# Moving one of six operand loads behind the landing of an adding DMA

### What is the reference?

```python
x = x + layernorm(attn(layernorm(x)))
x = x + layernorm(ffn(layernorm(x)))

def attn(h):                        # per head, scale = 1 / sqrt(32)
    q, k, v = split_head(h @ Wq.T + bq), split_head(h @ Wk.T + bk), split_head(h @ Wv.T + bv)
    probs = softmax(einsum('bhqd,bhkd->bhqk', q, k) * scale)
    return merge(einsum('bhqk,bhkd->bhqd', probs, v)) @ Wo.T + bo

def ffn(h):
    # dense h @ W.T, plus two of eight experts of rank 16, weighted by the gate
    return h @ W.T + lora(h)
```

### What was edited?

Of the six loads of unit u+2 (0 to 2 go to `m_q`, 3 to 5 to `m_k`) number 3 is issued in the second group, behind the landing of unit u's first adding DMA, and no longer in the first group, behind the landing of unit u-1's last one. The first group has then three loads and the second three.

```diff
                     if exists(u + 2):
                         sp.wait_ge(pv_done, ESTEPS * u + LOAD_AFTER)
                         sp.wait_ge(acc_ended, dma_added(u - 1, 1, 6))
-                        mx.load(sp, u + 2, (r + 2) % RING, qk_hi, qk_lo, (0, 1, 2, 3))
+                        mx.load(sp, u + 2, (r + 2) % RING, qk_hi, qk_lo, (0, 1, 2))
                         sp.wait_ge(acc_ended, dma_added(u, 0, 3))
-                        mx.load(sp, u + 2, (r + 2) % RING, qk_hi, qk_lo, (4, 5))
+                        mx.load(sp, u + 2, (r + 2) % RING, qk_hi, qk_lo, (3, 4, 5))
```

### What did one profiled run look like?

One profiled execution on the slowest core, in us unless ns is written; L12 is line 12 of the kernel. 1 busy time (PEld: TensorE's weight loads), 2 busy tenths in 40 slices (PEclk: granted clock), 3 DMA queues, 4 the chain that ended last, 5 costly groups with the idle time before them and its releaser, 6 DMA issues.

```text
span 1438.0 us, 23597 instructions
## 1 busy us (share of the span) xinstructions
PE 1379.5 (96%) x6983; PEld 860.2 (60%) x6983; DVE 999.9 (70%) x1598; ACT 781.5 (54%) x1423; POOL 1029.3 (72%) x496
## 2 busy tenths in 40 slices
PE   6997999989999999999999999999899989999995
PEld 5786888864455545455545554555454358888884
DVE  5543444686777777777777777777675968888784
ACT  4212222105677767777777777777577744444442
POOL 0513433105899989999999999999799148888873
PEclk9998999998999999999999999999999999999998
DMA  8677775638387678777768776876767124444531
GB/s 316 230 192 255 241 254 207 182 141 189 86 182 163 146 173 174 161 156 176 168 156 186 163 159 155 191 161 153 159 151 175 40 75 135 128 124 134 122 103 38
DMA packets 129757, 233.55 MB, mean 162 GB/s; under 512 B 16476, under 2 KB 67348, under 8 KB 122004
## 3 DMA queue, kind: packets, MB, share of 16 engines
q1 hardware_dynamic: 121048, 169.83, 42.0%
q0 software_dynamic: 8640, 62.92, 21.6%
HBM read 109.93 MB, written 59.27 MB: 118 GB/s over the span
## 4 chain that ended last, share of the span: by engine, by line
PE 65%; DVE 3%; DMA 3%; issue 2%; SPq 1%; ACT 1%; POOL 1%; DVEq 0%; ACTq 0%; POOLq 0%
PE a_s L1248 17%; PE a_o L1260 15%; PE m_pm L733 14%; PE a_s L77 9%; PE a_o L77 4%; PE m_pm L77 3%; PE a_s L1284 2%; DMA a_acc_p<-a_probs 2%; DVE a_acc_p L1200 2%; DMA den_d<-a_den 1%; SPq L838 1%; ACT a_probs L1151 1%; DVE m_nmax L748 1%; PE m_pm L1773 1%; DMA s_rec<-rec_d 0%
## 5 line engine op out<-in xcount | busy, mean ns | idle before, releaser
L748 DVE TENSOR_REDUCE m_nmax<-m_pm 128x1 f32<-128x1024 f32 x512 | 602.6, 1217 | 190.8 <-PE m_pm L733 188.6
L1151 ACT ACTIVATE a_probs<-a_s 128x512 f32<-128x512 f32 x960 | 524.6, 598 | 200.1 <-PE a_s L1248 179.0
L1248 PE MATMUL a_s<-m_q,m_k 98*128 98x512 f32 x960 | 370.1, 427 | 9.9 <-ACT a_probs L1151 5.7
L1248 PEld LDWEIGHTS a_s<-m_q,m_k 98*128 98x128 f32 x960 | 181.9, 190 | 248.3 <-ACT a_probs L1151 182.2
L733 PE MATMUL m_pm<-m_k,m_q 96*128 96x512 f32 x1024 | 326.7, 401 | 2.8 <-DVE m_nmax L748 2.7
L1066 POOL TENSOR_TENSOR a_acc_b<-a_acc_b,a_probs 128x2048 f32<-128x2048 f32 x60 | 283.2, 4720 | 4.2 <-ACT a_probs L1151 1.4
L1260 PE MATMUL a_o<-a_probs,a_vs 128*32 128x512 f32 x2048 | 276.0, 611 | 4.2 <-ACT a_probs L1151 4.1
L733 PEld LDWEIGHTS m_pm<-m_k,m_q 96*128 96x128 f32 x1024 | 192.5, 191 | 44.3 <-DVE m_nmax L748 7.0
L1066 POOL TENSOR_TENSOR a_acc_p<-a_probs 128x2048 f32<-128x2048 f32 x30 | 138.6, 4621 | 103.1 <-ACT a_probs L1151 103.1
L1066 POOL TENSOR_TENSOR a_acc_b<-a_probs 128x2048 f32<-128x2048 f32 x30 | 146.3, 4876 | 3.9 <-ACT a_probs L1151 3.4
L1066 POOL TENSOR_TENSOR a_acc_p<-a_acc_p,a_acc_b 128x2048 f32<-128x2048 f32 x30 | 139.3, 4644 | 8.9 <-DMA a_acc_p<-a_probs 8.8
(11 more groups left out here) (145 smaller groups left out, 1949.5 us busy)
## 6 DMA issues: line engine op xcount, KB each, us to landing
a_acc_p<-a_probs POOLq DMA_DIRECT2D x60, 1024.0 KB, 8.8
qk_hi<-q_o_hi SPq DMA_DIRECT2D x64, 256.0 KB, 2.7
qk_lo<-q_o_lo SPq DMA_DIRECT2D x64, 256.0 KB, 2.9
m_q<-qk_hi SPq DMA_DIRECT2D x32, 512.0 KB, 6.5
m_k<-qk_hi SPq DMA_DIRECT2D x32, 512.0 KB, 10.7
v_d<-q_o_v SPq DMA_DIRECT2D x32, 256.0 KB, 2.3
m_q<-qk_lo SPq DMA_DIRECT2D x16, 512.0 KB, 8.8
m_k<-qk_lo SPq DMA_DIRECT2D x16, 512.0 KB, 5.0
```

The costliest lines, as they stand in the source:

```text
L748: self.nc.vector.tensor_reduce(self.nmax[:, r, m:m + 1], self.pm[:, m % 2], AX.X, ALU.max, negate=True).then_inc(self.taken[m % 2], 1)
L1151: nc.scalar.activation(probs[:, (ESTEPS * r + s) % SLOTS, h], score_bank(u, s, h), ACT.Exp, scale=SCALE).then_inc(s_taken, 1)
L1248: nc.tensor.matmul(score_bank(u, s, h), mx.k[r][0:STACK, h, kt * P:(kt + 1) * P], mx.q[r][0:STACK, h, half * QH:(half + 1) * QH], start=Tr ...
```

### How fast was the old version?

| what | value |
|---|---|
| time, median of 3 runs | 1442.27 us (1435.93 to 1443.34) |
| the profiled execution | 1439.83 us, span 1438.0 us |
| busy: PE, DVE, ACT, POOL | 96%, 70%, 54%, 72% of the span |
| adding DMAs (`a_acc_p<-a_probs`) | 60 of 1024 KB, 8.8 us from issue to landing (median) |
| loads `m_q<-qk_hi`, `m_k<-qk_hi` | 32 each of 512 KB, 6.5 and 10.7 us |
| loads `m_q<-qk_lo`, `m_k<-qk_lo` | 16 each of 512 KB, 8.8 and 5.0 us |

### Did it help?

Change in run time: +0.34%.

| | before | with the change |
|---|---|---|
| time, median | 1440.68 us | 1443.68 us |
| lowest to highest | 1435.83 to 1444.78 us | 1440.4 to 1452.45 us |
| ratio | | 1.0034 (95% interval 1.0020 to 1.0048) |
| the profiled execution, its span | 1439.83, 1438.0 us | 1447.85, 1446.0 us |

The kernel is slower by a third of a per cent, and clearly so: 0.2 to 0.5%. The ratio in the table is not that of the two medians, which stand 3.0 us or 0.21% apart. The forecast of 1442.0 us was a little too low and leaned to the wrong side. Nine of the twenty executions with the change took over 1445 us, and none of the twenty before; the profiled one with the change (1447.85 us) is one of these long ones.

What follows compares the result with a forecast made beforehand. The prediction took TensorE to bound the steady units, where the terms sum to 0, and put -0.3 us on the units before them: 1442.0 us against 1442.27 before, range 1436 to 1448 us.

Steps and rivals of the forecast that it cites:

- TensorE bounds the steady units, and the sum for them is 0: Steady attention units: TensorE is busy for all 51.00 us, GpSimd for 49.10, ScalarE for 36.71; the change adds 0 there.
- The first adding DMA lands about 1 us sooner, the second 1.0 us later: Each steady unit: one load fewer ahead of the first adding DMA; the second lands at 730.5 in place of 729.5.
- the 2.2 us between two loads: Second group of loads: one more load lands 2.2 us after the other (7.3 less 5.1), about 1.2 us offset by earlier start.
- GpSimd has 0.4 us to spare, and takes up a wait: Second adding DMA of a steady unit: GpSimd would wait 0.6 us, taken up by its idle 1.03 us before the next half.
- Only GpSimd's chain of additions can pass a late transfer on to TensorE: All units: a moved load costs time only through a late adding DMA, GpSimd's additions and the slots of the exponentials.
- Ahead of the steady units the change returns 0.3 us: One unit before the steady ones loses 0.86 us of TensorE; an earlier first landing may return some: -0.3 us.
- The way to a slower kernel: In 13 units GpSimd waits 1.8 us, recovers 1.03, loses 0.8 us each: some 1453 us; slower by over 0.5%: 0.15.

### Why was the prediction wrong?

**The measured outcome and its main cause.** The kernel became 0.34% slower (interval 0.20 to 0.48%); the medians are 1440.68 and 1443.68 us, 0.21% apart. The forecast was 0.3 us faster. The measured median lies in the forecast range of 1436 to 1448 us, but that range mostly held the spread between executions and says nothing for the mechanism. The main cause is unit 13, the first attention unit that is written out behind the loop. There, at step 8, ScalarE has no instructions to go on with: the profile puts down 5.60 us of idle time ahead of its copy of the outputs to "issue" (nothing of the program's own ended the wait) in the kernel before and 8.28 us with the change. In each of the eleven traces a transfer of the kind "instruction" ends 1.2 to 1.4 us ahead of that copy: at 1030.59 us before and at 1036.53 us with the change. That step falls just behind the second group of loads, the one behind the unit's first adding DMA, and the more loads there are in that group, the longer ScalarE's instructions take from its issue:

| loads in the second group of unit 13 | first of them issued to ScalarE's next instruction | ScalarE's wait | length of unit 13 |
|---|---|---|---|
| 0 (all six ahead) | none | 2.43 us | 53.1 us |
| 2 (change in the loop alone; the group went out as ScalarE ran dry) | 1.9 us | 2.03 us | 52.9 us |
| 2 (kernel before) | 7.5 us | 5.60 us | 57.7 us |
| 2 (reordered, see below: without the change, with it in the loop alone) | 7.6, 7.3 us | 5.84, 5.42 us | 58.4, 58.1 us |
| 2 (reciprocals a step later, no change) | 7.4 us | 5.93 us | 60.2 us |
| 3 (the change) | 10.7 us | 8.28 us | 60.8 us |
| 3 (in unit 13 alone) | 9.6 us | 6.83 us | 61.3 us |
| 3 (the change, reordered) | 10.3 us | 7.86 us | 60.7 us |
| 3 (the change, reciprocals a step later) | 9.7 us | 6.85 us | 60.3 us |
| 4 (in unit 13 alone) | 12.0 us | 7.59 us | 60.2 us |

"Reordered" means that VectorE takes the reciprocals of the unit before a step later and SyncE issues the rows of maxima ahead of the reciprocals' store and the load of v. Where ScalarE waits behind the group, its instructions come 7.3 to 7.6 us behind the issue of two loads, 9.6 to 10.7 of three and 12.0 of four, some 2 to 3 us more for each load of 512 KB. The wait itself grew less, by 0.9 to 2.7 us for the third load and by 2.0 us for a third and a fourth together, because the group also went out earlier: its first load 1.4 to 1.9 us before ScalarE ran dry with two loads, 2.4 to 2.9 us with three and 4.4 us with four. By time, the change in unit 13 alone made the kernel 0.17% slower (interval 0.01 to 0.33%), and with the reordering, in which the loop's part is gone, the kernel with the change in unit 13 too took 1445.58 us, and with the change in the loop alone 1441.97 us. So unit 13 stands for 0.17 to 0.25% of the 0.34%. One pair went the other way: with the reciprocals a step later but the rows of maxima not ahead, which made all units longer, the kernel took 1453.87 us with the change and 1455.05 us without, and unit 13 60.26 and 60.24 us.

The length of the unit is more than the wait: where ScalarE waited 5.4 us or more, TensorE's granted clock fell behind it, and stayed low for some 7 us in the kernel before, 10 us with the change and 14 us with the change in unit 13 alone, which fits the last having the longest unit 13 with a wait of 6.83 us only. Where ScalarE waited 2.03 or 2.43 us, the clock stayed at 1.00 there.

TensorE ran out of work behind ScalarE, and its granted clock went from 1.00 to 0.50, the level of 1.2 GHz. With the change, in slices of 2 us (the clock is the column after the fifth engine's):

```profile
1032.00:1034.00 2.00, 0.00 (x0) 0.00 (x0) 1.17 (x2) 0.00 (x0) 1.76 (x1) 0.79 1.04 221
1034.00:1036.00 2.00, 0.00 (x0) 0.00 (x0) 0.00 (x0) 0.00 (x0) 0.00 (x0) 0.50 1.11 230
1036.00:1038.00 2.00, 0.00 (x0) 0.00 (x0) 0.00 (x0) 0.17 (x1) 0.00 (x0) 0.50 1.05 221
1038.00:1040.00 2.00, 1.03 (x5) 0.49 (x9) 0.00 (x0) 2.00 (x5) 0.00 (x0) 0.50 0.95 200
```

The column behind the clock is the share of the DMA engines: they are full or nearly full throughout. Not all of that is the loads: the second adding DMA, 1 MB, goes out 1.1 us behind the first load of the group and is still under way; from 1036 to 1037 us, when the fetch runs, it moves 0.20 MB and the loads 0.01 MB, and the third load lands at 1039.38 us, behind ScalarE's copy at 1037.83. The runs moved loads only, so they show what one load more does, and not what part of the wait the adding DMA makes.

That fetches of instructions share the way with the data is what the Trainium skill leads one to look for ("Runtime: NRT & Kernel Launch", "Instruction fetch mechanics"): an engine's sequencer fetches its program through a DMA queue of its own while it executes, and a taken branch out of the window makes it wait for a fetch. The trace agrees on the queues (it lists transfers of the kind "instruction" in this stretch, of 0.01 to 0.02 MB). The place is not that of a taken branch: ScalarE runs dry half a unit, some 25 us, behind the first copy of unit 13, in straight code. On the same page the cost of going on in a straight line is called mostly hidden; here it was 2.0 and 2.4 us where next to nothing of the loads stood in the way (with all six ahead they moved 0.01 MB from 1027 to 1030 us) and 5.4 to 8.3 us behind two or three. By "DMA: Bandwidth & Descriptors", "Queues, rings and completion order", a DMA engine takes turns between queues packet by packet, by which a small fetch should pass between the loads; the table above, where the time to the next instruction grows by the loads ahead, goes against a plain reading of that, and what happens inside the queues no run here shows.

**Step by step.**

- *TensorE bounds the steady units, and the sum for them is 0.* Right. It is busy for 51.00 of 51.00 us with the change as well, and a steady unit is 51.0 us long in both.
- *The first adding DMA lands about 1 us sooner, the second 1.0 us later.* The first was better than that: it landed 6.9 us behind its issue in place of 8.7, 1.8 us sooner. The second took 10.5 us in place of 10.4 in the unit read for the forecast, and some 0.5 us more over the seven steady units (10.5 to 11.0 in place of 9.9 to 10.7), as the group beside it went out 1.6 us sooner. The mechanism held, the term was about twice too large, and nothing hung on it. One reading behind it was loose: the 2.2 us between two loads are the difference of their times from issue; they land 2.6 us apart, as the second is issued 0.4 us later.
- *GpSimd has 0.4 us to spare, and takes up a wait.* It needed to take up almost nothing: 0.6 us of waits for DMAs in all between 650 and 1000 us.
- *Only GpSimd's chain of additions can pass a late transfer on to TensorE.* This is the step that failed. Steady units were taken for all units. The trace of the kernel before already showed where the path was different: unit 13's stretch had only 46.42 us of TensorE work in 51, at a clock of 0.93, and ScalarE's 5.60 us of idle time with "issue" as its end. The added load goes out right there. The forecast put 0 for it; it was worth 2.4 us (the change in unit 13 alone against the kernel before) to 3.6 us (reordered, with the change everywhere against the loop alone).
- *Ahead of the steady units the change returns 0.3 us.* Not borne out, and its path was incomplete. Of the profiled executions the one with the change lost 1.39 us in unit 3 and won back 0.29 in unit 4. In unit 3 the chain of waits ran through an adding DMA before, and with the change through the sums of the unit before, for which VectorE waits. SyncE stored them at about the same time, yet loaded them later; first before, then with the change:

```profile
516.35 0.62 SPq L983 DMA_DIRECT2D den_d<-a_den  x1
523.85 0.35 SPq L997 DMA_DIRECT2D a_den_c<-den_d  x1
```

```profile
516.06 0.62 SPq L983 DMA_DIRECT2D den_d<-a_den  x1
527.67 0.35 SPq L997 DMA_DIRECT2D a_den_c<-den_d  x1
```

Before it is 7.5 us from the store of the sums to their load in another layout, with the change, where three loads stand ahead of the store, 11.6 us. Part of that came back, as the load itself landed in 1.8 us in place of 3.7, and VectorE waited 2.1 us for it in both. What differed besides was the clock: TensorE's fell to 0.50 in unit 3 with the change and not before. But it fell there too in the trace with the change in unit 13 alone, whose loop is that of the kernel before, and that trace has the longest second half of unit 3, 29.35 us. So the 1.39 us are not shown to be the change's. In the traced execution with the change in the loop alone it was 12.2 us from store to load in unit 3, and in unit 1 a similar delay made TensorE wait 2.39 us, and, with the clock at half behind it, cost 6.6 us. With the reciprocals a step later and the rows of maxima ahead, VectorE did not wait, and the kernel with the change in the loop (1441.97 us) was no slower than the one without (1443.20 us).

- *The way to a slower kernel: 2.2 us on the second adding DMA in each of 13 units, 1453 us.* It did not come to pass: GpSimd waited 0.6 us for DMAs in all from 650 to 1000 us, and the steady units stayed at 51.0 us. The loss that is shown lies in unit 13.

**What stays open.** The loop's part is seen in traces of single executions and not in times: with the change in the loop alone the ratio was 1.0008, with an interval from 0.9987 to 1.0030. What is left of the 0.34% beside unit 13, about 0.1 to 0.2%, fits it but is not proved by it. Unit 3 alone differs by 3.5 us between traced executions with the same loads in the loop (its second half took 25.83 to 29.35 us), so one trace of each kernel can't size it. The trace of the change is of a long execution: it is 8.0 us longer than that of the kernel before, where the medians are 3.0 us apart, and of these 8.0 us 2.15 arose ahead of the attention units that the change touches and 1.96 behind unit 13; why some executions are long is open. And the other way round, with all loads of unit 13 ahead of the adding DMA ScalarE's wait fell to 2.43 us, but the time did not fall (ratio 0.9997): the first adding DMA landed after 13.8 us, and GpSimd waited 4.26 us for it.

### What carries over to other kernels?

A transfer that is moved has to be priced at every place where it now stands, and the first pass of a loop and the code behind its last one are places of their own: look for a row whose idle time ends in "issue", and at what is in the DMA engines at that instant. Loads that are far from late themselves can still hold up small transfers issued behind them, such as sums of 8 KB that another engine's order of instructions waits for. And when a steady unit is full to the last tenth of a microsecond, the answer to "does it matter" lies in the units that are not.

### What did the runs show of the hardware?

- ScalarE, running straight on through the code of the first unit behind a loop, stood without instructions for 2.0 to 2.4 us where next to nothing of the loads stood in the way, and for 5.4 to 8.3 us with two or three loads of 512 KB and, behind them, an adding DMA of 1 MB issued up to 2.9 us before it ran dry. A recorded fetch of 8 KB ended 1.2 to 1.4 us ahead of its next instruction in each of eleven traces.
- A gap of TensorE of some 7 us was accompanied and followed by slices of 2 us with a granted clock of 0.50, and 2.7 us more of ScalarE's wait (8.28 less 5.60) became 3.1 us of unit 13. A gap of 2.39 us of TensorE in unit 1 of one trace was followed by the same fall.
- A unit's first adding DMA of 1 MB took 6.9 to 7.0 us with three loads issued ahead of it and 8.5 to 9.3 us with four in steady units. In unit 13 it took 6.9 us with two, 8.2 to 9.0 with three, 9.2 to 9.7 with four (11.8 us where the four went out 2.4 us later), and 13.8 us with six.
